# Dealing a head pair's attention between row tiles, earlier bias requests, and zeroing shared by two engines, in a graph layer on Trainium2

### What does this kernel compute?

```python
xn = _layernorm(x)
# graph convolution: c = w * rsqrt(w_out[src] * w_in[dst]), degrees on both sides
agg = segment_sum((xn * rsqrt(deg_out))[src] * c, dst) * rsqrt(deg_in)
gnn = relu(agg @ W + b)
# linear attention, 16 heads of 64
q, k, v = split(xn @ W_qkv + b_qkv)
pq, pk = elu(q) + 1, elu(k) + 1
kv = einsum('bshd,bshm->bhmd', pk, v)
z = 1.0 / (einsum('bshd,bhd->bsh', pq, pk.sum(axis=1)) + 1e-06)
attn = einsum('bshd,bhmd,bsh->bshm', pq, kv, z)
x = x + gnn + attn
x = x + mixture_of_experts(_layernorm(x))     # 8 experts, top 2, capacity
```

### What does the change do?

The last head pair's five units go to the slots of `TAIL` in the first two row tiles after the query phase, and VectorE does the second half of the next weight split ahead of that attention. The query biases of both halves come in one transfer at the start; the second half's key and value biases are requested when the first half's values are through, and no longer wait for the attention's stores. VectorE zeroes 46 of the 100 blocks of `adj` in the query phase of the second half, GpSimd the other 54 after the last attention unit and the stores. The chunk groups begin in graph row tile 4 (slot 32) and no longer in tile 2.

```diff
+TAIL = [(0, 4), (0, 6), (1, 0), (1, 2), (1, 4)]
-GT0 = 2
+START = 32
+ZEROS = 46 * BW
-        bq = at(WR + 51072, [128, PAIRS], F32, "bq")
+        bq = at(WR + 51072, [128, HG, PAIRS], F32, "bq")
-        SPOTS = 8 * (2 * NT - GT0)
+        SPOTS = 8 * (2 * NT) - START
...
 # scalar
-            for cg in range(HG):
-                act.wait_ge(bias_free, cg + 1)
+            def bias_rows(cg):
                 for k in range(2):
                     act.dma_start(bkv[:, k, :], bqkv[cg * SC + (k + 1) * D:cg * SC + (k + 1) * D + SC].partition_broadcast(TT)).then_inc(bias_in, 16)
-                act.dma_start(bq[:, :], bqkv[cg * SC:(cg + 1) * SC].rearrange("(j p) -> p j", p=128),
-                              allow_slow_non_contiguous=True).then_inc(bias_in, 16)
+            act.wait_ge(bias_free, 1)
+            bias_rows(0)
+            act.dma_start(bq[:, :, :], bqkv[0:D].rearrange("(g j p) -> p g j", p=128, g=HG),
+                          allow_slow_non_contiguous=True).then_inc(bias_in, 16)
+            for cg in range(HG):
...
                 act.wait_ge(phik_ok, cg * NT + NT)
-                act.wait_ge(bias_in, cg * 48 + 48)
+                if cg == 0:
+                    act.wait_ge(kv_evac, 2 * NT)
+                    act.wait_ge(bias_in, 48)
+                    bias_rows(1)
...
 # gpsimd
+            pool.wait_ge(at_mm, 20 * HG)
+            pool.wait_ge(q_evac, 12 * HG)
+            for a, b, c in ((ZEROS, 75 * BW, 0), (86 * BW, NB * BW, 0), (75 * BW, 86 * BW, 1)):
+                pool.wait_ge(sa_st[c], 64)
+                nc.gpsimd.memset(adj[:, a:b], 0.0).then_inc(adj_zero, 1)
...
 # vector
-                dve.wait_ge(bias_in, cg * 48 + 48)
+                dve.wait_ge(bias_in, 48 + 32 * cg)
...
+                    if cg == HG - 1 and q in (4, 5, 7, 8):
+                        k = (4, 5, 7, 8).index(q)
+                        v.memset(adj[:, k * ZEROS // 4:(k + 1) * ZEROS // 4], 0.0)
+                split_lo(cg * 3 + 3, s0_hi, s0_lo, range(4, 8))
                 attention(cg, PAIRS - 1, st)
-                split_lo(cg * 3 + 3, s0_hi, s0_lo, range(4, 8))
-                for c in range(2):
-                    dve.wait_ge(sa_st[c], cg * 32 + 32)
-                v.memset(mv[:, :], 0.0).then_inc(bias_free, 1)
-            step = NB * BW // 4
-            for k in range(4):
-                v.memset(adj[:, k * step:(k + 1) * step], 0.0)
...
+            dve.wait_ge(adj_zero, 3)
             dve.wait_ge(rl_in, 16)
...
 # tensor
+            def last_pair(cg, i, s):
+                if (i, s) in TAIL:
+                    attend(cg, PAIRS - 1, (TAIL.index((i, s)),))
...
-                    ins = row_tile(P[0:TT, i % 4, :], i, cg * 3, i == 0, i == NT - 1)
+                    def between(s, i=i, cg=cg):
+                        if cg:
+                            last_pair(cg - 1, i, s)
+                    ins = row_tile(P[0:TT, i % 4, :], i, cg * 3, i == 0, i == NT - 1, between)
...
-                attend(cg, PAIRS - 1)
...
                 def between(s, n=n):
+                    last_pair(HG - 1, n, s)
                     for k in groups_at(n, s):
```

More of the change, by code:

```diff
@@ L317, in build @@
         adj_sum = sem("adj_sum")
+        adj_zero = sem("adj_zero")
         ch_mm = sem("ch_mm")
@@ L383, in in_two @@
                 queue.dma_start(dst[r], src[r]).then_inc(done, 16)
-        SPOTS = 8 * (2 * NT - GT0)
+        SPOTS = 8 * (2 * NT) - START
         def groups_at(n, s):
-            at_ = 8 * (n - GT0) + s
-            return [k for k in range(NGR) if n >= GT0 and k * SPOTS // NGR == at_]
+            at_ = 8 * n + s - START
+            return [k for k in range(NGR) if k * SPOTS // NGR == at_]
         block = ctx.enter_context(nc.Block())
@@ L530, in _ @@
                         act.wait_ge(phiq_ok, cg * 12 + (q - 1))
-                    act.activation(e_b[:, q % 2, 0:n], P[:, q % 4, 0:n], ACT.Exp, bias=bq[:, j:j + 1]).then_inc(act_step, 1)
-                    act.activation(t_b[:, q % 2, 0:n], P[:, q % 4, 0:n], ACT.Relu, bias=bq[:, j:j + 1]).then_inc(q_evac, 1)
+                    act.activation(e_b[:, q % 2, 0:n], P[:, q % 4, 0:n], ACT.Exp, bias=bq[:, cg, j:j + 1]).then_inc(act_step, 1)
+                    act.activation(t_b[:, q % 2, 0:n], P[:, q % 4, 0:n], ACT.Relu, bias=bq[:, cg, j:j + 1]).then_inc(q_evac, 1)
             def weighted(k):
@@ L910, in attention @@
                     st.then(v.reciprocal(z, z))
-                    if gg == 0 and j >= 2:
-                        dve.wait_ge(sa_st[j % 2], cg * 32 + 16)
+                    if gg == 0 and (cg or j >= 2):
+                        dve.wait_ge(sa_st[j % 2], cg * 32 + 16 * (j // 2))
                     for t in range(2):
@@ L1303, in kv_tile, with attend @@
                 ins.then_inc(kv_mm, 1)
-            def attend(cg, j):
+            def last_pair(cg, i, s):
+                if (i, s) in TAIL:
+                    attend(cg, PAIRS - 1, (TAIL.index((i, s)),))
+            def attend(cg, j, units=range(5)):
                 pe.wait_ge(phiq_ok, cg * 12 + 3 * (j + 1))
@@ L1308, in attend @@
                     pe.wait_ge(kvblk_ok, cg * 8 + 8)
-                for gg in range(5):
+                for gg in units:
                     u = 5 * j + gg
```

### What does the profiler show before the change?

How to read it: one execution, slowest core, us unless ns; L and a number is a source line. 1 busy time by engine, 2 the same in 40 slices (tenths; PEclk the granted TensorE clock), 3 DMA queues, 4 the chain that set the end, 5 groups by cost and what they waited for, 6 DMA issues and landing times.

```text
span 1623.9 us, 22578 instructions
## 1 busy us (share of the span) xinstructions
PE 1387.7 (85%) x7584; PEld 1168.4 (72%) x7584; DVE 942.0 (58%) x1863; ACT 437.4 (27%) x871; POOL 645.0 (40%) x585
## 2 busy tenths in 40 slices
PE   1479999769998879999969999634999999999996
PEld 1357779757778857777747777423897897897894
DVE  7966555636655378888856455692436436436431
ACT  2112011202011225665540000211324324324320
POOL 3588888888888512222201111053021221221210
PEclk9999999979999889999989999555999999999998
DMA  4321121231121220000054433136275575575531
GB/s 136 78 67 16 41 54 19 34 83 15 42 55 18 56 85 21 20 20 20 21 159 124 138 112 114 65 93 185 65 209 172 144 205 182 147 203 187 148 105 34
DMA packets 71084, 149.94 MB, mean 92 GB/s; under 512 B 20410, under 2 KB 30818, under 8 KB 71009
## 3 DMA queue, kind: packets, MB, share of 16 engines
q1 hardware_dynamic: 45400, 108.64, 21.2%
q0 software_dynamic: 23600, 38.82, 11.4%
q10 hardware_dynamic: 2009, 1.51, 0.3%
HBM read 116.24 MB, written 34.91 MB: 93 GB/s over the span
## 4 chain that ended last, share of the span: by engine, by line
PE 74%; DVE 14%; DMA 5%; issue 4%; ACT 1%; POOL 1%; ACTq 0%; SPq 0%; POOLq 0%; DVEq 0%; PEldq 0%
PE P L1236 20%; PE P L1237 20%; PE P L1238 20%; PE P L1388 7%; PE P L1482 2%; PE P L1441 1%; DMA bq<-bqkv 1%; DMA yraw<-y_d 1%; DVE s_lo L830 1%; PE P L1301 1%; PE P L1380 1%; DVE hits L1156 1%; PE P L1315 1%; DMA attn_d<-sa 1%; PE P L1261 1%
## 5 line engine op out<-in xcount | busy, mean ns | idle before, releaser
L699 POOL DMA_INDIRECT rec_d<-rec_b,place_e x320 | 405.4, 1267 | 133.3 <-issue 133.3
L1236 PE MATMUL P<-s_hi,xt_hi 128*125 128x512 f32 x480 | 203.6, 424 | 3.9 <-DVE s_lo L830 3.9
L1237 PE MATMUL P<-s_lo,xt_hi 128*125 128x512 f32 x480 | 191.5, 399 | 0.0
L1238 PE MATMUL P<-s_hi,xt_lo 128*125 128x512 f32 x480 | 191.3, 399 | 0.0
L1236 PE MATMUL P<-ex_hi,s_hi 128*128 128x392 f32 x512 | 176.7, 345 | 5.1 <-PE P L1238 5.1
L1237 PE MATMUL P<-ex_lo,s_hi 128*128 128x392 f32 x512 | 175.2, 342 | 0.0
L766 POOL DMA_INDIRECT out<-arow,places_tok x32 | 41.6, 1299 | 335.1 <-DVE arow L1207 335.1
L1238 PE MATMUL P<-ex_hi,s_lo 128*128 128x392 f32 x512 | 174.6, 341 | 0.0
L708 POOL TENSOR_TENSOR mvt<-ohd,rl_b 128x252 f32<-128x252 bf16 x104 | 64.1, 616 | 197.6 <-DVE ohd L994 197.6
L1196 DVE TENSOR_TENSOR gf<-sg,P 128x392 f32<-128x392 f32 x32 | 18.0, 563 | 205.9 <-ACT sg L630 205.9
L612 ACT CAST s_hi<-raw 128x512 fp32r<-128x512 f32 x192 | 107.3, 621 | 78.6 <-DMA raw<-wgate 46.7
(11 more groups left out here) (246 smaller groups left out, 2750.0 us busy)
## 6 DMA issues: line engine op xcount, KB each, us to landing
raw<-wmain SPq DMA_DIRECT2D x32, 512.0 KB, 5.3
raw<-wpre SPq DMA_DIRECT2D x32, 512.0 KB, 5.3
raw<-wgate SPq DMA_DIRECT2D x32, 512.0 KB, 4.5
raw<-wpost SPq DMA_DIRECT2D x32, 512.0 KB, 4.8
rec_d<-rec_b,place_e POOLq DMA_INDIRECT x320, 2.6
attn_d<-sa SPq DMA_DIRECT2D x8, 625.0 KB
xin<-x SPq DMA_DIRECT2D x10, 448.0 KB
y_d<-ty SPq DMA_DIRECT2D x20, 224.0 KB
```

The lines of the kernel that those rows point to most:

```text
L699: pool.indirect_dma_start(out=rec_d, out_offset=bass.IndirectOffsetOnAxis(ap=place_e[:, k:k + 1], axis=0), in_=rec_b[:, k, :].bitcast(F32) ...
L1236: mm(out, lh, rh, start=first, stop=False)
L1237: mm(out, lh, rl_, start=False, stop=False)
L1238: return mm(out, ll, rh, start=False, stop=last)
```

### How fast was the old version?

| what | value |
|---|---|
| time, median of 3 | 1627.86 us (1626.81 to 1630.96) |
| profiled execution | 1625.6 us, span 1623.9 us |
| TensorE matmul busy | 1387.7 us (85%) |
| VectorE busy | 942.0 us (58%) |
| ScalarE / GpSimd busy | 437.4 / 645.0 us |
| chain that ended last | PE 74%, DVE 14%, DMA 5%, issue 4% |
| mean granted TensorE clock | 0.935 |
| TensorE / VectorE busy, 640 to 720 us | 77.06 / 70.14 of 80 us |
| last store of a graph row tile (`y_d<-ty`) on the chain | 1.78 us |
| GpSimd's zeroing of 125x1200 float32 (`vo`) | 1.098 us |

### What was predicted before the run?

The prediction took TensorE to bound the kernel: 14 us saved at the first boundary, 2 lost on the bias load, 4 saved at the second boundary, 1 lost to denser groups: 15 us, so 1612.5 us, range 1602 to 1622.

### What happened to the run time?

The kernel now needs 0.9% less time.

The changed kernel takes 1612.84 us (median of five, 1610.34 to 1619.02) against 1627.86 us (1623.94 to 1631.41): a ratio of 0.991, interval 0.9881 to 0.9939, 15.0 us less. The forecast was 1612.5 us. The profiled execution took 1619.02 us, the longest of the five, so its stages are read against those of before one by one, not by their sum. Stages whose code is the same differ by up to 3.1 us between the two traces (the one behind the last graph row tile took 62.0 us before and 65.1 after), so a difference of that size in a single stage proves nothing.

The account below looks back on a forecast made before the run.

Parts of the forecast that it names:

- first boundary: End of the first half's queries: TensorE's waits of 4.2 and 12.5 us, 16.7 us together, go; 14 us saved.
- none of its 3: After the second half's queries and in the chunk groups: 4 us saved, less about 1 us for denser chunk groups.
- 2.5 us as price: After the first half's queries: about 1 us more of small matmuls, and some 1.5 us of wait for VectorE kept.
- Bias load at the start: At the start: the query bias load, 8.73 us, fetches twice as many single words; 2 us lost, fully on the path.
- Second boundary: After the second half's queries: the 2.5 us query-piece wait goes, much of the first chunk group's wait stays; 4 us saved.
- denser groups: Chunk groups after the second half's queries: packed more densely, with VectorE already 88% busy, they cost about 1 us.
- 10.5 us wait of the first chunk group: TensorE's wait for VectorE's zeroing of the adjacency; zeroing should now be ready in time, but ScalarE may not be.
- 7 to 10 us of the forecast: First chunk group: wait remaining because ScalarE must copy row tiles 0 to 3 before weighting, each copy awaiting a store.
- some 8: After the second half's queries: the last attention store was to move some 8 us later.
- 2 to 3: Before the first chunk group: two more row tile stores were to follow at 2 to 3 us each.

### Why was the prediction right, and which of its terms were not?

The time, 1612.84 us, came out within half a microsecond of the forecast (1627.86 less the 15 us of its sum is 1612.9, written as 1612.5). The way, less waiting of TensorE at the first boundary, was right; that the number is so close is luck. In the traces the first boundary gave 18.9 us where the sum had 14, and the second none of its 3, and these errors cancelled.

**The main cause** of the 15 us is the end of the first half of the heads, by itself: with the change made there alone the kernel took 1610.74 us, ratio 0.9881, at least the gain of the whole change (0.991). What lets it happen is the early request of the second half's biases. In the kernel before, that request stood behind the last attention store, and TensorE waited 12.5 us at the end of the second key tile. The chain that ended last of that kernel has both transfers, one behind the other (start, us, what):

```profile
331.84 7.79 DMA attn_d<-sa
...
341.31 11.38 DMA bq<-bqkv
```

With the biases asked for early and nothing else the wait is gone and the time 0.995; with the attention dealt out and the biases still late the wait is 20.2 us and the time 1.0037. Dealing out moves the store later, by 3.7 us counted from the last sorting step of the query phase, and brings TensorE to its wait 5.6 us sooner, so it pays only when nobody stands behind the store.

**First boundary, forecast 14 us saved.** The forecast took away two waits, 4.2 us for the last query piece and 12.5 us for the one-hot, and kept 2.5 us as price. Idle time of TensorE there fell by 14.3 us, as forecast; what is left is a wait of 1.9 us for VectorE's weight split and one of 0.8 us for the one-hot. Matmul time of the same stretch fell by another 4.6 us, 65.86 to 61.25 us, which the sum did not have: the mean granted clock was 0.88 before and 1.00 after. Before, TensorE ran at 0.50 for 4 us behind the shorter of these waits and at 0.54 for 4 us behind the longer. A clock of 0.50 is the lower of its two levels, 1.2 GHz, and 0.54 nearly so. The Trainium skill, "TensorE: Matmul & The Clock Gate", Part 1, says that the default state is the throttled one and that activity releases the throttle, and lists two states, 1.2 and 2.4 GHz; the trace agrees, with 0.54 in the 4 us after the long wait and 1.00 in the 11.3 us that follow. So in this trace the removed waits gave back their length and about a third more. In the kernel with the first boundary alone, where the 1.9 us wait was followed by 3.5 us at 0.58, the matmuls took 62.42 us, which makes it a quarter.

**Bias load at the start, forecast 2 us lost.** It took 9.39 us against 8.73, and the first wait behind it 3.6 us against 3.1: about half a microsecond. In the two other kernels whose chain shows the wider load it took 9.17 and 8.83 us, and the narrow one with the attention dealt out alone 8.83. Doubling the single words cost at most 0.7 us, far less than in proportion.

**Second boundary, forecast 4 us saved, less 1 us for denser groups.** The forecast doubted that the 10.5 us wait of the first chunk group would go, because ScalarE must first copy row tiles whose stores queue behind the attention store and a weight load. The doubt was right, and for the reason given: 8.7 us of wait were left, inside the 7 to 10 us of the forecast. One size in it was off: the attention store started 10.94 us behind VectorE's last query piece, before it was 7.28 us: 3.7 us later and not some 8. Row tile 1 was copied 6.3 us later, and the next two copies followed 3.2 us apart, where the forecast had 2 to 3. What failed is the size of the gain. From VectorE's last query piece to the last graph row tile the kernel before, the changed one, the one with the first boundary alone and the one with the early biases alone took (window, length, then as above):

```profile
559.50:826.30 266.80, 248.01 (x1752) 196.57 (x1752) 219.98 (x361) 140.51 (x339) 64.34 (x105) 0.96 0.10 33
544.90:815.70 270.80, 248.62 (x1747) 196.44 (x1745) 208.47 (x356) 140.18 (x340) 80.29 (x116) 0.97 0.11 33
543.00:810.70 267.70, 246.54 (x1752) 195.46 (x1752) 219.84 (x360) 140.53 (x339) 76.53 (x115) 0.97 0.11 33
548.20:819.70 271.50, 249.27 (x1752) 197.96 (x1752) 219.95 (x360) 140.53 (x339) 70.19 (x110) 0.95 0.11 33
```

So the changed kernel took 4 us more and not 3 less; but the last two kernels have this stretch as before, and lie at 267.7 and 271.5 us. A loss is therefore not shown, only that no gain is seen. The terms that the sum missed or had too small: a wait of 2.3 us for the records ahead of the one for ScalarE; waits for VectorE's one-hots inside the denser groups, 4.7 us against 2.1; and the lower clock behind the wait, 10.1 us at 0.53 against 5.3 us at 0.50. A kernel without any of this second part was no slower (0.9881), so the dealt attention, the shared zeroing and the later start of the groups at this place are worth nothing that can be measured.

**ScalarE was not the only late one.** When it weighted the first two groups ahead of its copies, the 8.7 us went, yet the kernel took 1610.06 us, ratio 0.9877 (0.9861 to 0.9892), and its interval overlaps that of the changed kernel (0.9881 to 0.9939). TensorE then waited 4.1 us for the edge records and 2.2 us for ScalarE's clearing, and stayed at the lower clock for 17.3 us. The records are loaded when GpSimd's 320 scatters have ended, at about 557 us before and after, since they are issued back to back with 0.3 us between them and wait for nothing that the change moves. In the kernel before the load went out at 559.1 us and took 4.8 us; in the changed one it went out at 561.2 us, when the last scatter had landed, and took 9.2 us, beside an attention store and weight loads that before came only from 566.8 us on. The records were there at about 570.5 us. The forecast had no term for this chain: whatever brings TensorE to the first group earlier than that now meets the records.

**What stays open.** The first boundary's gain with both parts was 19 us and with the biases alone 8 us, while the two stretches at that boundary differ by only 3.6 us in the traces. The other 7 us or so lie in stages with the same code, most of them later, of which part is the store and load at the second boundary and part the clock; no run separates them. Nor is it shown whether denser groups alone cost time, since no kernel changed only that.

### What carries over to other kernels?

Ask for a small load when its buffer is free, not behind a store that happens to come before it in the program; and move work out of the way only after checking who waits for its output, since spreading it out makes that output later. When one wait is taken away, write down the arrival time of every input of the waiting instruction: here zeros at 568, records at 571 and weights at 580 us, so each cure is worth only the distance to the next. Count a wait of TensorE with the slower matmuls that follow it in the trace, not by its length alone. And check a forecast term by term even where its time is hit: here the terms were off by up to 5 us and cancelled.

### What did the runs show of the hardware that was not expected?

How long TensorE stays at the lower clock behind a wait does not follow the length of the wait. In the same chunk groups it ran at 0.50 for 4.7 us behind a wait of 12.4 us, at 0.50 for 9.1 us behind one of 13.5 us, and at 0.53 for 10.1 us behind one of 8.7 us (with one of 2.3 us just ahead of it). The longest such stretch stood behind one of the shortest waits: with ScalarE's weighting moved ahead of its copies, a wait of 4.1 us was followed by 17.3 us at 0.51, with a second wait of 2.2 us inside it.

A store of a row tile that takes 1.8 us alone took 9.45 us when it was issued behind an attention store and four weight loads, in a stretch (562 to 572 us) with a DMA share of 0.92 and 324 GB/s. The Trainium skill, "DMA: Bandwidth & Descriptors", section "Issuing engines are not separate DMA queues", says that transfers issued by ScalarE, SyncE or GpSimd run on the same 16 DMA engines and interleave. That fits the record load issued by GpSimd, which landed in 9.2 us in that stretch, and in 4.8 us in the kernel before, where it went out 7.7 us ahead of the attention store.
